# Pooling in the first stage: the pooling columns become the stationary operand, a pair of batches at a time

### What does this kernel compute?

```python
def _L0_tok_ref(x, Wq, Wk, Wv, gamma, beta):          # x is 32 x 256 x 256
    q, k, v = x @ Wq, x @ Wk, x @ Wv
    attn_weight = softmax(q @ k.T / sqrt(256))         # 256 x 256 for each batch
    pooled = attn_weight.reshape(B, 64, 4, 256).mean(axis=2)
    attn = pooled @ v
    z = layernorm(attn) * gamma + beta
    return z
h = _L0_tok_ref(x, ...)
h = h + _L0_attn_ref(_layernorm(h), ...)               # low-rank mixes, then a scan over time
h = h + _L0_ffn_ref(_layernorm(h), ...)                # mixture of experts
```

### What was edited?

The probabilities become the moving operand (256 columns) and the 32 pooling columns the stationary one; the four halves of a pair of batches go to four groups of 32 output partitions. Two transpositions turn the result back, so pooling has two copies for each pair, of 256 columns each. `px_mm` comes a pair later than its pooling, in the same steps as its pair's turn back; `px` is copied once a pair. `attn_mm`, the moments and the norms move to the odd steps. The list of loads is not touched.

```diff
+        pool_sb = sb("pool_sb", [P, N])
-        ps_pool = ps[:, 4, 0:2 * T].rearrange("p (c t) -> p c t", c=2)
-        ps_px = ps[:, 5, 0:KC * T].rearrange("p (c t) -> p c t", c=KC)
+        ps_pool = ps[:, 4, 0:N]
+        ps_poolT = ps[:, 4, N:2 * N].rearrange("p (c n) -> p c n", c=2)
+        ps_px = ps[:, 5, 0:KC * P].rearrange("p (c b t) -> p c b t", c=KC, b=2)
...
-            def pool_mm(n, par):
-                pe.wait_ge(er_ready, n + 1)
-                wait(pe, pool_copied, n)
+            def pool_mm(p):
+
+                pe.wait_ge(er_ready, 2 * p + 2)
+                wait(pe, pool_copied, 2 * p)
                 half_t = T // 2
-                for kc in range(2):
+                for par in range(2):
                     for qc in range(2):
-                        last = pe.matmul(ps_pool[:, kc, qc * half_t:(qc + 1) * half_t],
-                                         probs[:, par, qc, kc * P:(kc + 1) * P], pool_r[:, par, qc, :],
+                        at = par * T + qc * half_t
+                        last = pe.matmul(ps_pool[at:at + half_t, :], pool_r[:, par, qc, :], probs[:, par, qc, :],
                                          start=True, stop=True)
                 last.then_inc(pool_done, 1)
 
+            def pool_tr(p):
+                pe.wait_ge(pool_copied, 2 * p + 1)
+                for kc in range(2):
+                    last = pe.transpose(ps_poolT[:, kc, :], pool_sb[:, kc * P:(kc + 1) * P], c.ident[:])
+                last.then_inc(pool_done, 1)
+
             def px_mm(n, half, par):
                 pe.wait_ge(x_loaded[par], 16 * (half + 1))
-                pe.wait_ge(pool_copied, n + 1)
-                wait(pe, px_copied, n)
+                pe.wait_ge(pool_copied, 2 * half + 2)
+                wait(pe, px_copied, half)
...
             def step(n, half, par, inner=False):
                 if inner or n < B:
                     s_mm(n, par)
-                if inner or 1 <= n <= B:
-                    pool_mm(n - 1, 1 - par)
-                if par == 0 and (inner or n >= 6):
-                    tr_mm(half - 3)
-                if inner or n + 1 < B:
-                    g_mm(n + 1, half + par, 1 - par)
-                if inner or 1 <= n <= B:
-                    px_mm(n - 1, half + par - 1, 1 - par)
-                if par == 0 and (inner or 2 <= n <= B):
-                    attn_mm(half - 1)
+                if par == 0:
+                    if inner or n >= 2:
+                        pool_tr(half - 1)
+                    if inner or n >= 6:
+                        tr_mm(half - 3)
+                    if inner or n + 1 < B:
+                        g_mm(n + 1, half, 1)
+                    if inner or n >= 2:
+                        px_mm(n - 2, half - 1, 0)
+                else:
+                    if inner or n >= 3:
+                        px_mm(n - 2, half - 1, 1)
+                    if inner or n + 1 < B:
+                        g_mm(n + 1, half + 1, 0)
+                    if inner or n >= 3:
+                        attn_mm(half - 1)
+                    pool_mm(half)
...
             def step(n, half, par, inner=False):            # ScalarE
-                if inner or 1 <= n <= B:
-                    copy_pooled(n - 1, 1 - par)
-                if inner or n < B:
-                    exps(n, par)
+                if par == 0 and (inner or n >= 2):
+                    copy_pooled(half - 1)
+                if par == 1 and (inner or n >= 3):
+                    copy_px(half - 1)
+                exps(n, half, par)
                 if inner or n + 1 < B:
                     copy_g(n + 1, 1 - par)
-                if inner or 1 <= n <= B:
-                    copy_px(n - 1, half, 1 - par)
+                if par == 1:
+                    copy_pool(half)
...
                 if par == 1 and (inner or n >= 3):          # VectorE
+                    dve.wait_ge(attn_done, half)
+                    moments(0, ps_attn)
                     norms(half - 1, first=inner or n <= B + 1, second=inner or n >= 5)
                 if par == 0 and (inner or n >= 6):
                     copy_xnT(half - 3)
                 if par == 0 and (inner or 4 <= n <= B + 2):
                     affine(half - 2)
-                if par == 0 and (inner or 2 <= n <= B):
-                    dve.wait_ge(attn_done, half)
-                    moments(0, ps_attn)
```

More of the change, by code:

```diff
@@ L393, in s_mm @@
                 last.then_inc(s_done, 1)
-            def pool_mm(n, par):
-                pe.wait_ge(er_ready, n + 1)
-                wait(pe, pool_copied, n)
+            def pool_mm(p):
+                pe.wait_ge(er_ready, 2 * p + 2)
+                wait(pe, pool_copied, 2 * p)
                 half_t = T // 2
+                for par in range(2):
+                    for qc in range(2):
+                        at = par * T + qc * half_t
+                        last = pe.matmul(ps_pool[at:at + half_t, :], pool_r[:, par, qc, :], probs[:, par, qc, :],
+                                         start=True, stop=True)
+                last.then_inc(pool_done, 1)
+            def pool_tr(p):
+                pe.wait_ge(pool_copied, 2 * p + 1)
                 for kc in range(2):
-                    for qc in range(2):
-                        last = pe.matmul(ps_pool[:, kc, qc * half_t:(qc + 1) * half_t],
-                                         probs[:, par, qc, kc * P:(kc + 1) * P], pool_r[:, par, qc, :],
-                                         start=True, stop=True)
+                    last = pe.transpose(ps_poolT[:, kc, :], pool_sb[:, kc * P:(kc + 1) * P], c.ident[:])
                 last.then_inc(pool_done, 1)
@@ L407, in px_mm @@
                 pe.wait_ge(x_loaded[par], 16 * (half + 1))
-                pe.wait_ge(pool_copied, n + 1)
-                wait(pe, px_copied, n)
+                pe.wait_ge(pool_copied, 2 * half + 2)
+                wait(pe, px_copied, half)
                 for ec in range(KC):
                     for k in range(2):
-                        last = pe.matmul(ps_px[:, ec, :], x_in[:, par, k, ec * P:(ec + 1) * P],
-                                         pooled[:, par, k, :], start=(k == 0), stop=(k == 1))
+                        last = pe.matmul(ps_px[:, ec, par, :], x_in[:, par, k, ec * P:(ec + 1) * P],
+                                         pooled[:, k, par, :], start=(k == 0), stop=(k == 1))
                 last.then_inc(px_done, 1)
             def attn_mm(p, last_pair=False):
-                pe.wait_ge(px_copied, 2 * p + 2)
+                pe.wait_ge(px_copied, p + 1)
                 if last_pair:
@@ L518, in step @@
                     s_mm(n, par)
-                if inner or 1 <= n <= B:
-                    pool_mm(n - 1, 1 - par)
-                if par == 0 and (inner or n >= 6):
-                    tr_mm(half - 3)
-                if inner or n + 1 < B:
-                    g_mm(n + 1, half + par, 1 - par)
-                if inner or 1 <= n <= B:
-                    px_mm(n - 1, half + par - 1, 1 - par)
-                if par == 0 and (inner or 2 <= n <= B):
-                    attn_mm(half - 1)
+                if par == 0:
[15 more added lines that the diff above has]
+                    pool_mm(half)
             steps(pe, step)
             s_mm(B - 1, 1)
-            pool_mm(B - 2, 0)
-            px_mm(B - 2, (B - 2) // 2, 0)
+            px_mm(B - 3, PAIRS - 2, 1)
             pe.wait_ge(w_in, 16 * len(MIX_WEIGHTS))
@@ L538, in _ @@
             low1(0)
-            pool_mm(B - 1, 1)
+            attn_mm(PAIRS - 2)
+            pool_mm(PAIRS - 1)
             low2(0, range(3))
-            px_mm(B - 1, (B - 1) // 2, 1)
+            pool_tr(PAIRS - 1)
             low2(0, (3,))
+            px_mm(B - 2, PAIRS - 1, 0)
+            px_mm(B - 1, PAIRS - 1, 1)
+            hidden(0)
             attn_mm(PAIRS - 1, last_pair=True)
-            hidden(0)
             low1(1)
@@ L565, in copy_g, with copy_pool, copy_pooled, exps @@
                 act.copy(g_sb[:, par, :, :], ps_g[par]).then_inc(g_copied, 1)
[L567 to L572, removed]
+            def copy_pool(p):
+                act.wait_ge(pool_done, 2 * p + 1)
+                wait(act, pool_done, 2 * p)
+                act.copy(pool_sb[:], ps_pool).then_inc(pool_copied, 1)
+            def copy_pooled(p):
+                act.wait_ge(pool_done, 2 * p + 2)
+                wait(act, px_done, 2 * p)
+                act.copy(pooled.rearrange("p c b t -> p c (b t)"), ps_poolT).then_inc(pool_copied, 1)
+            def exps(n, half, par):
                 act.wait_ge(nb_ready, n + 1)
-                wait(act, pool_done, n - 1)
+                wait(act, pool_done, 2 * half - 1)
                 act.activation(probs[:, par, 0, :], ps_s[par][:, 0, :], ACT.Exp, bias=neg_mx[:, par, 0:1],
@@ L578, in exps, with copy_px @@
                                scale=float(E) ** -0.5, accum_out=row_sum[:, par, 1:2]).then_inc(exp_done, 1)
[L580 to L584, removed]
```

(25 more changed lines are left out.)

### Where does the old version spend its time?

How to read it: one execution, slowest core, us unless ns; L and a number is a source line. 1 busy time by engine, 2 the same in 40 slices (tenths; PEclk the granted TensorE clock), 3 DMA queues, 4 the chain that set the end, 5 groups by cost and what they waited for, 6 DMA issues and landing times. The chain is left out here.

```text
span 1273.7 us, 17146 instructions
## 1 busy us (share of the span) xinstructions
PE 1033.3 (81%) x4608; PEld 748.5 (59%) x4608; DVE 910.9 (72%) x1918; ACT 398.5 (31%) x819; POOL 608.6 (48%) x709
## 2 busy tenths in 40 slices
PE   7999999999974777777777437507999999999994
PEld 6888887767651222222222125405788888888883
DVE  2667677899985999999999778594654555555531
ACT  2333332788880000000000023303444443443431
POOL 0000000245566999999999666337633232332321
PEclk9999999999996999999999867657999999999997
DMA  6232321021116133320330141104633432432113
GB/s 177 82 91 74 91 74 42 12 81 50 75 69 112 20 49 50 50 46 3 49 49 8 33 177 63 58 0 149 190 96 67 125 94 65 125 100 59 26 25 79
DMA packets 108390, 91.90 MB, mean 72 GB/s; under 512 B 55397, under 2 KB 100073, under 8 KB 108201
## 3 DMA queue, kind: packets, MB, share of 16 engines
q1 hardware_dynamic: 91944, 78.54, 22.0%
q0 software_dynamic: 7680, 10.49, 5.0%
q10 hardware_dynamic: 8704, 2.10, 1.0%
HBM read 68.83 MB, written 24.38 MB: 73 GB/s over the span
## 5 line engine op out<-in xcount | busy, mean ns | idle before, releaser
L1781 PE MATMUL ps_ffn<-ffn_w,ffn_xT 128*128 x960 | 234.9, 394 | 3.1 <-DVE ffn_xT L1874 3.1
L1023 PE MATMUL ps_scan<-scan_outer,ident 128*128 128x512 f32 x256 | 138.2, 622 | 76.3 <-DVE scan_outer L1035 76.3
L1781 PEld LDWEIGHTS ps_ffn<-ffn_w,ffn_xT 128*128 128x128 f32 x960 | 176.1, 189 | 40.8 <-issue 3.8
L1053 DVE TENSOR_TENSOR scan_prod<-ps_scan,scan_vec 128x1024 f32<-128x1024 f32 x128 | 155.6, 1215 | 3.8 <-PE ps_scan L1023 3.6
L1880 DVE TENSOR_TENSOR ffn_hid_f<-ps_ffn,ffn_silu 128x512 f32<-128x512 f32 x80 | 55.3, 691 | 126.4 <-PE ps_ffn L1781 76.1
L1023 PEld LDWEIGHTS ps_scan<-scan_outer,ident 128*128 128x128 f32 x256 | 43.7, 190 | 160.2 <-DVE scan_outer L1035 143.5
L344 POOL TENSOR_TENSOR mix_rt<-mix_rn 128x32 f32<-128x32 f32 x24 | 11.5, 477 | 264.4 <-DVE mix_rn L67 263.1
L1020 PE MATMUL ps_scan<-scan_kv,ident 128*128 128x512 f32 x256 | 132.3, 599 | 0.5 <-POOL scan_kv L977 0.5
L977 POOL TENSOR_TENSOR scan_kv<-scan_vec 128x1024 f32<-128x1024 f32 x64 | 128.7, 2012 | 1.0 <-DMA scan_vec<-scan_rows 0.7
L1801 PE MATMUL ps_ffn<-ffn_w,ffn_hid 128*128 x320 | 122.7, 417 | 3.0 <-DVE ffn_hid L1884 2.2
L1392 ACT ACTIVATE out_sq<-out_yc 128x512 f32<-128x512 f32 x8 | 5.0, 630 | 366.8 <-DVE out_yc L1437 366.8
(11 more groups left out here) (375 smaller groups left out, 2186.6 us busy)
## 6 DMA issues: line engine op xcount, KB each, us to landing
raw<-in_w SPq DMA_DIRECT2D x27, 1024.0 KB, 5.2
scan_vec<-scan_rows SPq DMA_DIRECT2D x28, 320.0 KB, 7.3
gate<-in_xT SPq DMA_DIRECT2D x32, 256.0 KB, 2.9
raw<-in_x SPq DMA_DIRECT2D x32, 256.0 KB, 2.7
scan_rows<-mix_scan SPq DMA_DIRECT2D x8, 768.0 KB, 3.6
scan_rows<-mix_v_raw SPq DMA_DIRECT2D x8, 256.0 KB, 2.1
scan_rows<-mix_scan SPq DMA_DIRECT2D x8, 256.0 KB, 2.1
y_rows<-scan_y ACTq DMA_DIRECT2D x32, 64.0 KB, 5.0
```

The costliest lines, as they stand in the source:

```text
L1023: pe.matmul(ps[:, h, :], c.ident[:], outer[:, h, :], start=False, stop=True, skip_group_check=True).then_inc(added[h], 1)
L1053: dve.tensor_tensor(prod[:, tau % 4, h].rearrange("p m (i e) -> p m i e", e=GC), state, vecs, ALU.mult).then_inc(prod_ready[h], 1)
L1781: last = pe.matmul(ps_up[:, s % 2, m, :], xT[:, t % 2, a, k, :], w13[:, bass.ds(slots[t], 1), m, b, k, h * HN:(h + 1) * HN].rearrange("p o ...
```

### How fast was the old version?

| what | value |
|---|---|
| median of 3 runs | 1277.35 us (1274.55 to 1279.06) |
| the profiled execution's own time, and its span | 1275.4 us, 1273.7 us |
| granted TensorE clock, mean of the span | 0.932 |
| steady pair of batches, from one x load to the same two batches on | 12.52 us |
| `s_mm` L391 / `g_mm` L382, mean of a row | 386 / 386 ns |
| `pool_mm` L401 / `px_mm` L412, mean of a row | 266 / 269 ns |
| L720 (from PSUM), L722, L723: the moments | 426, 177, 154 ns |
| L706, L707: row maxima and their scaling | 688, 169 ns |
| L575, L577 with their sums read: the exponentials | 475 + 194, 466 + 200 ns |
| L565: copy of G | 587 ns |
| xT load (256 KB), issue to landing, median | 2.9 us |

### What was expected?

TensorE, hardly idle at 12.52 us a pair, would wait for late xT loads: 16.6 us a pair, 4.1 more in 14 odd steps, 57 us, plus 1 to 2 at the stage's end. Forecast 1335 us, range 1316 to 1353.

### Did it help?

The kernel now needs 8.5% more time.

| kernel | median us | against the kernel before |
|---|---|---|
| before | 1276.07 (4 runs) | |
| after | 1382.76 (4 runs, 1380.57 to 1389.24) | 1.0846, 95% interval 1.0821 to 1.087 |

The change makes the kernel 106.7 us slower. The forecast was 1335 us: the right side, but 48 us too little, outside its range.

What follows compares the result with a forecast made beforehand.

Steps and rivals of the forecast that it cites:

- The wait for xT: Odd steps of the batch loop: xT lands at 6.6 us, so G starts then instead of at 2.6; 57 us in all.
- the sum: Odd step: px ends near 2.8 us, xT issued 3.7, lands 6.6; then 10.0 us to the next odd score product.
- TensorE's clock: Batch loop: no lower clock was priced; the G product was taken at 1.8 us, the Wv product at 1.2.
- The last leg of the chain: Behind the norms in each pair: row maxima of the even batch 0.9 us, exponentials 1.0, copy of G 0.6.
- the chain through the norms: Batch loop, from G through Wv product, moments and norms to the next odd score product: 12.6 us a pair.
- The rest of the change: Pooling in the batch loop, taken alone: about the same TensorE time, a 0.35 us wait gone, gain 0 to 5 us.
- The strongest way to the other side: Batch loop: xT in time, column groups side by side, up to 1.3 us less per pair, near 1257 us; chance faster 0.03.

### Why was the prediction wrong?

The forecast was 1335 us; 1382.76 was measured. The forecast saw the late load and priced it, and its sum put at nothing a term of almost the same size: TensorE's lower clock behind the gap. The main cause of the outcome is the place of one load in SyncE's list. In each odd step TensorE computes the scores of one batch and then G of the next, even batch, for which it needs that batch's transposed input xT. The load of this xT stands behind a load of x that waits for the px product (pooled probabilities times x) of two batches earlier, and the change moved that px product from the step before to directly ahead of the G product. With only the list of loads reordered, the changed kernel took 1288.0 us instead of 1382.8. That is 94.7 of the 106.7 us.

- **The wait for xT: right in kind, a little too small.** Said: G starts at 6.6 us behind the odd score product instead of 2.6, and nothing gives this back, 57 us. In the trace of the changed kernel it starts 6.74 to 7.66 us behind, 7.2 in the mean, after TensorE has been idle for 3.96 to 4.9 us. The px product ends and xT is issued when the sum said (2.8 and 3.7 us); the landing took longer than the 2.9 us that the sum used, 3.4 in the median. With dummy matmuls in the gaps, so that the clock stayed up, the kernel took 1341.5 us, and with the loads reordered instead 1288.0: 53.5 us for the wait.
- **TensorE's clock: the step that failed.** The sum took G at 1.8 us, the Wv product at 1.2 and all others at the durations of a TensorE that is hardly ever idle, when the change was about to make it idle for 4 us in every pair; it put the lower clock at nothing and gave no reason. The granted clock was 1.00 in the loop before and 0.84 after; in the pair shown the eight rows of the odd G product took 3.61 us behind the gap, against 1.99. Dummy work in the gaps, with every load as late, brought the clock to 1.00, the same rows to 1.99 us and the time down by 41.3 us, of the 48 us that the forecast missed. That is the missing term, 3.05 us per pair (20.50 to 17.45). The kernel before shows the same with nothing but a later xT load: clock 0.89, G rows 3.45 us, 1340.2 us. This hangs together with the Trainium skill, page "TensorE: Matmul & The Clock Gate", section "What's actually happening": the slow level is the default and recent activity lifts it. The trace agrees, with the G rows between 3.17 and 3.78 us behind each of the 14 gaps.
- **The last leg of the chain: another one than forecast.** Said: behind the norms the pair goes on over row maxima, exponentials and the copy of G, 2.5 us, so 12.6 us a pair for the chain through the norms, or 16.6 with the late load. But the change put the Wv product (`attn_mm`), and with it the norms, behind the odd G product, and the transposition of xn, which stands ahead of the even G product, needs them. So TensorE waits there for up to 1.9 us in each pair, and then come this transposition, the even G product and a px product: 2.9 us at full clock. That makes 13.0 us with the loads reordered, and 14.6 in the pairs where this gap also took the clock along. With late loads and full clock a pair took 17.45 us where 16.6 was forecast; the longer landing and this leg make up the difference about equally.
- **The rest of the change: wrong in sign.** Said: taken alone it would give 0 to 5 us. With the loads reordered it cost 13.9 us (1288.0 against 1274.2 in the same comparison). The work did shrink: pooling took 2 x 0.85 us of TensorE in a pair, and then 0.57 us and 0.4 for the two transpositions. It was the wait for the norms that turned it into a loss. Norms shorter by eight small instructions moved the kernel with reordered loads from 1288.0 to 1255.9 us and the kernel before only from 1274.4 to 1268.0.
- **The strongest way to the other side: its premise held, its outcome did not.** It had xT in time and the four column groups (the four groups of 32 output partitions) running side by side, and an end near 1257 us. They did run side by side: with the loads reordered, eight pooling rows of 256 columns begin at 123.33 us and the next product at 123.90, so 0.57 us, where eight rows of the G product take 1.73. That is 3.0 times as fast. The Trainium skill, same page, section "Measured speedup vs the span model", has 2.38 times for three column tiles of 512 columns; the trace fits its direction with four. It shortens the pair only where nothing else waits: to 11.43 us with reordered loads and short norms.

The parts add up (the kernel before stood at 1276.1, 1274.2 and 1274.4 us in the comparisons that these times come from, so differences between them are good to about 2 us). A pair took 12.64 us before, 13.5 with the loads reordered, 17.45 with late loads at full clock, 20.50 as changed: 0.9 for the new order (about half of it clock), 3.9 for the wait, 3.05 for the clock, 7.86 in all. Times 14 pairs, 110 us, which is how much later the mixes behind the loop began.

Not tried: the transposition of xn behind the even G product in place of shorter norms. How much of the 13.9 us this alone would give back stays open. The profiled run with the loads reordered lost 8.7 us up to the mixes; where the other runs lost a few us more stays open as well.

### What carries over to other kernels?

When a step moves to another place in the order, go through every list that waits on its semaphore, the untouched ones too: in a list that is served in order, a load that is not needed yet holds back the one behind it. Put loads in the order in which their waits are met. And when a forecast opens a gap on TensorE, price the rows behind the gap at the lower clock: here it cost another 3.05 us a pair on a wait of 3.9. An engine that becomes faster gains nothing while the chain beside it is the longer one, and its idle time can make it slower.

### What did the runs show that was not expected?

- A gap of 1.9 us on TensorE, with a transposition of 0.4 us behind it, was at times followed by the lower clock: with the loads reordered, the G product behind it took 1.89 us in one pair and 3.20 us in the next. With the gap cut to 0.32 us this no longer happened from 20 to 180 us.
- 24 more matmul rows in the two gaps of each pair made the changed kernel 41.3 us faster, though every load was as late as before.
- A landing of xT took 2.9 us (median) before and 3.4 us after, where three loads (x, xT, xT) go within 1.5 us once the px product is done; in one pair G came 3.95 us behind the issue. With the loads reordered it took 2.7 us. That the loads in flight together make it longer fits this, but no run shows it alone.
